# Column tiles of a selective scan walked row by row at the PSUM side

**Trace summary.** The page is one execution under the profiler, slowest core; times in us unless marked ns, Lnnn a source line. Parts: engine busy times, 40 slices in busy tenths (PEclk is TensorE's granted clock), DMA queues, the critical chain, the costliest instruction groups (busy, mean ns, idle before and its releaser), DMA issues.

```text
span 12614.4 us, 104789 instructions
## 1 busy us (share of the span) xinstructions
PE 10546.6 (84%) x25904; PEld 3671.1 (29%) x25904; DVE 11446.9 (91%) x7742; ACT 5635.8 (45%) x7011; POOL 9691.0 (77%) x4292
## 2 busy tenths in 40 slices
PE   6888878888788887888878888788887888878887
PEld 2222232223322233222332223222232222322222
DVE  7999889997899978999789997899979999799995
ACT  3444444444444444444444444444444444444443
POOL 4999659995599956999469994699937999379992
PEclk8999989999899998999989999899998999989996
DMA  3666436664366634666346663466635666256661
GB/s 108 195 196 195 138 111 195 196 194 127 123 192 199 195 114 130 195 198 192 107 139 194 198 195 97 148 195 198 193 89 161 194 197 193 77 177 197 200 195 54
DMA packets 587162, 2078.37 MB, mean 165 GB/s; under 512 B 86860, under 2 KB 87404, under 8 KB 583334
## 3 DMA queue, kind: packets, MB, share of 16 engines
q1 hardware_dynamic: 586502, 2071.12, 54.5%
HBM read 2041.42 MB, written 29.36 MB: 164 GB/s over the span
## 4 chain that ended last, share of the span: by engine, by line
issue 30%; DVE 26%; PE 23%; POOL 13%; ACT 5%; DMA 1%; DVEq 1%; SPq 0%; POOLq 0%; ACTq 0%
DVE work L1191 17%; POOL work L1384 9%; PE ps L595 5%; ACT ps L872 4%; DVE ps L1173 3%; POOL work L1394 3%; PE ps L521 2%; PE ps L593 2%; PE ps L580 2%; PE ps L546 1%; POOL both L1368 1%; PE ps L543 1%; PE ps L667 1%; DVE ps L1124 1%; DMA work<-bc 1%
## 5 line engine op out<-in xcount | busy, mean ns | idle before, releaser
L1384 POOL TENSOR_TENSOR work<-work 128x1024 f32<-128x1024 f32 x3072 | 7169.8, 2356 | 852.9 <-DVE work L1191 844.8
L1191 DVE TENSOR_TENSOR_SCAN work<-work,carry,ps 128x1024 f32<-128x1024 f32 x1728 | 3974.9, 2328 | 0.0
L593 PE MATMUL ps<-work,ident 128*128 128x512 f32 x8192 | 3961.4, 617 | 5.6 <-ACT y L891 5.6
L580 PE MATMUL ps<-stack,sel_b 96*128 96x512 bf16 x4608 | 1501.9, 410 | 1686.8 <-DVE work L1191 1648.7
L1173 DVE TENSOR_TENSOR ps<-both,ps 128x1024 f32<-128x1024 f32 x2304 | 2755.9, 1216 | 135.3 <-PE ps L580 121.3
L876 ACT ACTIVATE work<-both,a_neg 128x1024 f32<-128x1024 f32 x2304 | 2554.5, 1140 | 264.2 <-DVE work L1191 233.3
L872 ACT ACTIVATE ps<-both,a_neg 128x1024 f32<-128x1024 f32 x768 | 858.8, 1118 | 2882.3 <-DVE work L1191 2882.3
L593 PEld LDWEIGHTS ps<-work,ident 128*128 128x128 f32 x8192 | 1640.8, 200 | 1673.5 <-issue 1387.3
L595 PE MATMUL ps<-work,fold 128*64 128x512 f32 x4096 | 2029.4, 631 | 25.9 <-ACT y L891 22.3
L1394 POOL TENSOR_TENSOR work<-both,work 128x1024 f32<-128x1024 f32 x768 | 1805.9, 2351 | 6.7 <-POOL both L1368 3.5
L1191 DVE TENSOR_TENSOR_SCAN work<-ps,carry,work 128x1024 f32<-128x1024 f32 x576 | 1353.4, 2350 | 108.0 <-ACT carry L883 55.2
(11 more groups left out here) (158 smaller groups left out, 7633.1 us busy)
## 6 DMA issues: line engine op xcount, KB each, us to landing
work<-bc SPq DMA_DIRECT2D x2560, 512.0 KB, 4.3
work<-bc SPq DMA_DIRECT2D x2560, 256.0 KB, 5.2
bc<-proj SPq DMA_DIRECT2D x128, 128.0 KB, 4.6
both<-in_x SPq DMA_DIRECT2D x8, 1536.0 KB, 9.3
work<-in_x SPq DMA_DIRECT2D x8, 1536.0 KB, 6.2
out<-y SPq DMA_DIRECT2D x8, 1536.0 KB, 5.1
y<-in_conv_w SPq DMA_DIRECT2D x1, 864.0 KB
sel_b<-in_sel_b SPq DMA_DIRECT2D x1, 576.0 KB
```

Source lines behind the costliest of these rows:

```text
L580: m = pe.matmul(bank(2 * x_pair(u) + q), sel_b[:, u, :], stack[0:96, tile.s % 2, q * T:(q + 1) * T], start=True, stop=True)
L593: m = pe.matmul(bank(YB + q), ident[:, :], p, start=(u == 0), stop=(u == U0 - 1))
L1191: dve.tensor_tensor_scan(scan_order(h[:, u % HR, :], tile.k), scan_order(decay, tile.k), scan_order(new, tile.k), 0.0 if tile.first else c ...
L1384: pool.tensor_tensor(c_, h[:, u % HR, :], c_, ALU.mult).then_inc(p_done, 1)
```

**Timings so far.**

| | before |
|---|---|
| median of 3 runs | 12656.37 us (12615.23 to 12829.67) |
| the profiled execution | 12616.58 us, span 12614.4 us |
| VectorE busy | 11446.9 us (91%) |
| TensorE busy | 10546.6 us (84%) |
| GpSimd busy | 9691.0 us (77%) |
| ScalarE busy | 5635.8 us (45%) |

**Task.**

```python
x_flat = xa.reshape(B, D_INNER, L)
x_wh = xa.transpose(0, 1, 3, 2).reshape(B, D_INNER, L)
x_hwwh = jnp.stack([x_flat, x_wh], axis=1)
xs = jnp.concatenate([x_hwwh, jnp.flip(x_hwwh, -1)], axis=1)
x_dbl = jnp.einsum('bkdl,kcd->bkcl', xs, x_proj_w)       # the projection
...
delta = jax.nn.softplus(dts + dt_proj_b[None, :, :, None])
# _selective_scan, step by step:
    dA = jnp.exp(dl[..., None] * A)
    h = dA * h + (dl * ul)[..., None] * Bl[:, :, None, :]
    y = jnp.einsum('bkdn,bkn->bkd', h, Cl)
...
y1 = out_y[:, 0]
inv = jnp.flip(out_y[:, 2:4], -1)
y2 = inv[:, 0]
y3 = out_y[:, 1].reshape(B, D_INNER, W, H).transpose(0, 1, 3, 2).reshape(B, D_INNER, L)
y4 = inv[:, 1].reshape(B, D_INNER, W, H).transpose(0, 1, 3, 2).reshape(B, D_INNER, L)
y = (y1 + y2 + y3 + y4)
```

**Modification.** For odd directions both sides of three operations are walked in another order. Before, each read (or wrote) the SBUF side with a stride of 64 elements and the PSUM side contiguously. Now the inner loop runs along an image row: 8 adjacent elements for a matmul, 16 for the copy, at the SBUF side, and a stride of 64 elements at the PSUM side. The operations are the matmuls of the projection (reading `xa`, `xb`), those that add the earlier directions (reading `y0`, `y1`), and the copy of y (writing `y0`, `y1`). Values, places, number and order of the instructions stay. Even directions are unchanged.

```diff
+        def by_row(ap, k):
+
+            return ap if k % 2 == 0 else ap.rearrange("p w h -> p h w")
+
...
-                        pe.matmul(bank(MB + q), wx0[:, tile.k, :],
-                                  tile_of(xa, slice(0, P), tile.k, tile.pos, q, 2), start=True, stop=False)
+                        pe.matmul(by_row(shaped(bank(MB + q), tile.k), tile.k), wx0[:, tile.k, :],
+                                  by_row(tile_of(xa, slice(0, P), tile.k, tile.pos, q, 2), tile.k), start=True, stop=False)
                     else:
-                        mm = pe.matmul(bank(MB + q), wx1[:, tile.k, :],
-                                       tile_of(xb, slice(0, DH), tile.k, tile.pos, q, 2), start=False, stop=True)
+                        mm = pe.matmul(by_row(shaped(bank(MB + q), tile.k), tile.k), wx1[:, tile.k, :],
+                                       by_row(tile_of(xb, slice(0, DH), tile.k, tile.pos, q, 2), tile.k), start=False, stop=True)
...
-                    pe.matmul(ps[rows, YB + q, :], w_, tile_of(buf, rows, tile.k, tile.pos, q, 2),
+                    pe.matmul(by_row(shaped(ps[rows, YB + q, :], tile.k), tile.k), w_,
+                              by_row(tile_of(buf, rows, tile.k, tile.pos, q, 2), tile.k),
                               start=False, stop=False)
...
-                    act.copy(tile_of(y1 if half else y0, rows, tile.k, tile.pos),
-                             shaped(pair(YB, DH if half else P), tile.k)).then_inc(y_taken, 1)
+                    act.copy(by_row(tile_of(y1 if half else y0, rows, tile.k, tile.pos), tile.k),
+                             by_row(shaped(pair(YB, DH if half else P), tile.k), tile.k)).then_inc(y_taken, 1)
```

**Effect.** The edit saved 1.4% of the run time.

| | before | after |
|---|---|---|
| median | 12743.02 us (12615.23 to 12890.63, 4 runs) | 12458.48 us (12451.72 to 12462.13, 4 runs) |
| ratio | | 0.9859, 95% interval 0.9831 to 0.9887 |
| span of the profiled execution | 12614.4 us | 12449.8 us |
| TensorE busy, profiled execution | 10546.6 us | 10074.2 us |

The ratio leaves out executions of a kernel that lie over 1.5% above its fastest, and two of the four of before do; this matters here because, as the experiments show, what spreads the times of before is itself what the change removes. The kernel is 1.4% faster by the ratio, 2.2% by the medians, and its times no longer spread: 10 us between the fastest and the slowest, where before had 275 us.

A forecast was written before the change was run, and what follows sets the result against it. VectorE was taken to bound the scan. Some 12 us of its waits and about 1 us an image from the last copy made about 15 to 20 us of 12656, forecast 12635 us, between 12560 and 12740.

The forecast's parts named there:

- VectorE bounds the scans: In the scan: VectorE is the bound, busy 321.81 of 332 us in direction 0 and 324.14 in direction 1.
- The two directions take the same time, so the stride costs nothing on the clock: Scan directions 0 and 1: both take 332 us although column tiles read with a stride, so it costs no time today.
- At most 456 us of TensorE go, and the PSUM side may cost part of it again: Projection and additions in column tiles: 512 matmuls save at best 0.89 us each; the PSUM stride may cost part or all.
- the reserve: Column-tile matmuls: the stride moved to the PSUM side may take back part or all of at most 456 us.
- Some 12 us of VectorE's waits go: VectorE's 121.3 us wait for spread matmuls: column tiles hold half, the change takes a fifth, some 12 us.
- The last copy of y gives another 1 us each: End of each image's scans: the last copy of y, which nothing hides, may give another 1 us an image.
- Slower by 500 us if writing PSUM with a stride costs another 1.96 us a matmul: Units 1 to 5: half of 512 matmuls stall VectorE, 500 us, about 13150 us; chance of slower 0.08.
- no change: Whole launch: the time stays within 2%, with a chance of 0.88.

**Why the prediction was right on the class and wrong on the size.**

The main cause of the measured outcome, by the medians, is TensorE's clock behind the scans: of the 285 us between the medians, 12743.02 and 12458.48 us, it has 190. Before, TensorE stood idle for 1.95 us at the end of each image's scans, waiting for ScalarE's last copy of y, and in a part of the images its clock then fell to half (granted 0.50, 1.2 GHz) for 96 to 154 us, which costs some 45 to 60 us each time (such a stage behind the scans, or image, is called held). The change makes that copy 0.9 us shorter, and in its profile no stage is held. With this one copy changed alone the kernel took 12543.9 us, and with the old copy and a matmul that nothing reads put in the gap 12552.84 us, beside 12701.6 us of the kernel before. The second cause has the other 94 us: VectorE waits less in the scans, and the stages behind them begin sooner. How the two compare depends on how many images were held: between the two profiled executions, with one held image before and none after, the clock has about 60 of 165 us and the second cause the larger part.

- "VectorE bounds the scans." Right: with the stretches cut at the scans it is busy 317.56 of 326.8 us in direction 1 before and 316.57 of 322.1 us after. Of the 82 us won in the scans, 64 are idle time of VectorE; its busy time there fell by the other 18.
- "The two directions take the same time, so the stride costs nothing on the clock." Wrong, and the evidence was none: the two stretches had been cut to the same 332 us, so their length could not differ. Cut at their own scans, and averaged over the eight images, the first column direction took 325.9 us before and the first row direction 324.4 us, and the column directions became 3.1 and 4.2 us shorter by the change and the row directions 1.3 and 1.6 us. A row direction can gain as well since the projection is made a tile ahead.
- "At most 456 us of TensorE go, and the PSUM side may cost part of it again." Right in size; the reserve was not needed. The four groups of matmuls gave back 407 us, and the strided PSUM side cost nothing: 592 ns a record for the large additions, 1012 ns a copy. The Trainium skill, page "Advanced Engine Details and Errata", section "Memory Cachelines", says that SBUF slows down when each access falls on another line of 16 bytes; by that, reading with a step of 256 bytes is the slow way, and the trace agrees (1.96 us a strided matmul, 1.02 to 1.12 us with runs of 8 elements). The same section says that any non-contiguous pattern in PSUM slows matmuls markedly. Here it did not, with float32 and a step of 256 bytes, and the measurement decides.
- "Some 12 us of VectorE's waits go." Mis-sized: the scans became 82 us shorter, 75 to 89 against the three profiles with unchanged scans. The term was a fifth of half of the 121.3 us that VectorE waited for the matmuls that spread B into PSUM. That wait alone fell to 76.1 us, by 29 to 45. The projection brought most of it, as its matmuls stand in TensorE's order ahead of the spread ones in the first units of a tile: with it alone walked the new way the scans became 40 to 54 us shorter, with the copies alone 16 to 30, and with the additions alone no more than they differ from one execution to the next. At the place looked at in the third image the last projection matmul took 1.96 us and VectorE then waited 1.47 us for the spread one; after, it took 1.12 us and the wait was gone. An average over the tile hides that. The wait for ScalarE's carries, the other one that the prediction named, hardly changed (75.1 and 72.2 us).
- "The last copy of y gives another 1 us each." Right as far as it went: 0.85 us an image, and the last additions, which nothing hides either, another 1.7 us: 2.55 of the 2.9 us by which such a stage became shorter. But the step missed what else hung on this copy, and that is what failed most: the sum has no term for the clock. It starts from 12656 us, some 100 us above the 12553 us of the kernel before without a held stage. Of the 177 us between the forecast of 12635 us and the measured 12458.48 us, those are the one part, and the mis-sized waits of the step before, some 75 us, the other. The prediction took the granted clock of the profile for given, and did not ask what TensorE does after an idle stretch.
- "Slower by 500 us if writing PSUM with a stride costs another 1.96 us a matmul." It did not come to pass: the strided writes cost nothing, at 592 ns a record.

The time fell below the stated range of 12560 to 12740 us, on the side of the forecast and within the 2% by the ratio. That the class came right is in part luck: by the medians the gain is 2.2%, and how large it looks depends on how many images were held in the executions of the kernel before. A class forecast as "no change" hid a true gain of 1.4%.

The Trainium skill, page "TensorE: Matmul & The Clock Gate", section "What's actually happening", tells of the clock as gated down after idleness and released by activity. The first half agrees with the trace: the fall follows an idle stretch of 1.95 us, and not one of 1.10. The second half does not hold in these stretches: in a held one TensorE was busy 124.00 of 124.00 us and stayed at a granted 0.50. The section "Seeing it yourself" warns that the recorded clock can't always be trusted; here the lengths of the matmuls, 2.07 us against 1.12, bear the recorded clock out.

**What to carry to other kernels.**

Where TensorE waits for one copy between two long stretches of matmuls, look at the granted clock behind the wait in every repetition, and in more than one execution; times that lie in even steps hint at something that is lost or not lost a whole number of times. Before a part of a change is called dear or cheap by its own time, such a hold has to be counted apart: the projection alone and the additions alone, with gains of 40 to 54 us in the scans and of 1.7 us an image behind them, came out 1.6% and 1.0% slower. A matmul that nothing reads, put in the gap, both tests the idea and mends the kernel: 12552.84 beside 12701.6 us.

For float32 operands in SBUF with a large step (256 bytes here), walk them in short contiguous runs and leave the step to the PSUM side.

**What was not expected of the hardware.**

- Half the clock for 96 to 154 us on end, after 1.95 us of idleness. In 11 of the 13 held stages TensorE was busy throughout; in the two behind a last image it was busy for 135 of 154 us. In the same kernels the clock also falls within the scans, and there it returns after 3.4 to 10.2 us. Why it does not return in the layer norm's matmuls was not tested.
- Which images are held changes from execution to execution, and how many depends on the kernel: one and two of eight in the profiles of before, four with the additions alone, six with the projection alone. With the idle stretch at 1.95 us in all of them, the moment at which it ends, against the moments at which the clock can change, parts the 13 held stages from the 19 others without exception. No run shifted that moment alone.
- A matmul and a ScalarE copy with a step of 256 bytes on the PSUM side and runs of 8 or 16 float32 elements on the SBUF side ran as fast as contiguous ones (592 ns a record; 1012 ns a copy).
